# Patch embedding of a vision tower: from fp32 products to three fp32r passes with the weights as the standing operand

### Which function is being tuned?

```python
# x: 64 images x 3 x 224 x 224, float32
patches = x cut into 14 x 14 patches of 16 x 16 x 3      # (64, 196, 768)
h = einsum('bsk,ek->bse', patches, w) + b                # embedding, 128 wide
h = h + attention(layernorm(h))    # 8 heads of 64, causal over the 64 images, at each place
h = h + experts(layernorm(h))      # router, 6 experts of 341, gelu
```

### What does the change do?

The transposed pixels and the embedding's weights are kept as a high part in fp32r and a low part, the difference. The weights become the stationary operand and both tiles' pixels one moving operand of 256 columns, so the product is features x tokens; 18 products of three kinds (high x high, low weights, low pixels) replace 12 fp32 products. The result goes to bank 1, which the values use; ScalarE copies it out, TensorE turns it back with two transposes into half of bank 4, and VectorE adds the bias from there. VectorE makes the low pixels, four subtractions a step, one of them ahead of the residual. The second normalisation is applied a step later, the orders of TensorE, ScalarE and VectorE within a step are changed to fit, the sums for the router are taken in smaller spans, and some filling transposes at the end of the first stage are dropped.

```diff
-        xT = sb("xT", [P, 2, KT, P], at=one)
+        xT_hi = sb("xT_hi", [P, KT, 2, P], F32R, at=one)
+        xT_lo = sb("xT_lo", [P, KT, 2, P], F32R, at=one)
+        hT = sb("hT", [P, 2, P], at=one)
...
-        y_ps, h_ps = bank[7][:, 0:2 * D], bank[7][:, 2 * D:4 * D]
+        hb_ps = bank[4][:, 2 * P:4 * P]
+        y_ps, h_ps = bank[7][:, 0:2 * D], bank[1][:, 0:2 * D]
...
+            def take_h(m):
+                act.wait_ge(proj_ready, m.count(1, 1))
+                until(act, hb_ready, m.count(1, 0))
+                act.activation(hT[:, :, :], h_ps[:, :].rearrange("p (e t) -> p e t", t=P), ACT.Copy).then_inc(hT_done, 1)
...
+                def product(k, w, xs):
+                    return pe.matmul(h_ps[:, :], w[:, k, :], xs[:, k, :, :].rearrange("p e t -> p (e t)"),
+                                     start=(k == 0 and w is tw_hi and xs is xT_hi), stop=(k == KT - 1 and xs is xT_lo))
...
-                        mm = pe.matmul(h_ps[:, e * D:(e + 1) * D], xT[:, e, k, :], twT[:, k, :],
-                                       start=(k == 0), stop=(k == KT - 1))
+                        product(k, tw_hi, xT_hi)
+                for k in range(KT):
+                    product(k, tw_lo, xT_hi)
+                for h in range(HALVES):
+                    pe.wait_ge(xT_lo_done, m.count(4, 2 + h + 1))
+                    for k in range(h * KT // 2, (h + 1) * KT // 2):
+                        mm = product(k, tw_hi, xT_lo)
...
+            def turn_h(m):
+                pe.wait_ge(hT_done, m.count(1, 1))
+                until(pe, h0_done, m.count(2, 0))
+                for e in range(2):
+                    mm = pe.transpose(hb_ps[:, e * P:(e + 1) * P], hT[:, e, :], ident[:, :])
+                mm.then_inc(hb_ready, 1)
...
-                if key.real() and not key.first():
-                    turn_z(key)
+                if emb.real():
+                    turn_x(emb, 1, 0)
+                    turn_x(emb, 1, 1)
                 if prev.real():
                     attend(prev, 0)
                     attend(prev, 1)
-                if emb.real():
-                    turn_x(emb, 1, 0)
-                    turn_x(emb, 1, 1)
+                if key.real() and not key.first():
+                    turn_z(key)
...
                 if n.k == DUOS:
-                    idle_turns(6)
+                    idle_turns(3)
...
+            def split_x(m, e, h):
+                until(dve, proj_ready, m.count(1, 0))
+                dve.wait_ge(xT_done, m.count(4, 2 * e + h + 1))
+                k = slice(3 * h, 3 * h + 3)
+                dve.tensor_tensor(xT_lo[:, k, e, :], xT_ps[e][h][:, 0:3 * P].rearrange("p (k t) -> p k t", t=P),
+                                  xT_hi[:, k, e, :].bitcast(F32), ALU.subtract).then_inc(xT_lo_done, 1)
...
+                if emb.real():
+                    split_x(emb, 0, 0)
+                    if n.real():
+                        apply_mask(n, 0)
+                    split_x(emb, 0, 1)
...
+                if emb.real() and not n.first():
+                    split_x(emb, 1, 0)
                 if prev.real():
                     add_attention(prev, 0)
                     add_attention(prev, 1)
                 if n.real() and not late:
                     sum_and_invert(n, 0)
-                    sum_and_invert(n, 1)
+                if emb.real() and not n.first():
+                    split_x(emb, 1, 1)
```

More of the change, by code:

```diff
@@ L58 @@
 HALVES = 2
-SUMS = GRID
+SUMS = 2 * GRID - 2
+EARLY_SUMS = DUOS - 1 - (SUMS - 2)
 EARLY = 4
@@ L190, in build @@
         tok_bias = sb("tok_bias", [P, D], at=one)
-        twT = sb("twT", [P, KT, D], at=one)
+        tw_hi = sb("tw_hi", [P, KT, D], F32R, at=one)
+        tw_lo = sb("tw_lo", [P, KT, D], F32R, at=one)
         qk_hi = sb("qk_hi", [P, 2, PAIRS, D], F32R, at=one)
@@ L264, in build @@
         xT_ready, xT_done = sem("xT_ready"), sem("xT_done")
-        proj_ready, h0_done = sem("proj_ready"), sem("h0_done")
+        tw_split, xT_lo_done = sem("tw_split"), sem("xT_lo_done")
+        proj_ready, hT_done, hb_ready, h0_done = sem("proj_ready"), sem("hT_done"), sem("hb_ready"), sem("h0_done")
         stats_done = [sem("stats1_done"), sem("stats2_done")]
@@ L600, in _ @@
                 act.wait_ge(prep_pe, i + 1)
-                act.activation(twT[:, 3 * i:3 * i + 3, :], bank[i][:, 0:3 * P].rearrange("p (k e) -> p k e", e=D),
+                act.activation(tw_hi[:, 3 * i:3 * i + 3, :], bank[i][:, 0:3 * P].rearrange("p (k e) -> p k e", e=D),
                                ACT.Copy).then_inc(prep_ev, 1)
@@ L619, in take_x @@
                 act.wait_ge(xT_ready, m.count(4, 2 * e + h + 1))
-                until(act, proj_ready, m.count(2, e - 1))
-                act.activation(xT[:, e, 3 * h:3 * h + 3, :], xT_ps[e][h][:, 0:3 * P].rearrange("p (k t) -> p k t", t=P),
+                until(act, proj_ready, m.count(1, 0))
+                act.activation(xT_hi[:, 3 * h:3 * h + 3, e, :], xT_ps[e][h][:, 0:3 * P].rearrange("p (k t) -> p k t", t=P),
                                ACT.Copy).then_inc(xT_done, 1)
+            def take_h(m):
+                act.wait_ge(proj_ready, m.count(1, 1))
+                until(act, hb_ready, m.count(1, 0))
+                act.activation(hT[:, :, :], h_ps[:, :].rearrange("p (e t) -> p e t", t=P), ACT.Copy).then_inc(hT_done, 1)
             def take_v(n, a):
@@ L685, in step @@
                     exponent(n, 0)
-                if key.real() and not key.first():
-                    take_z(key)
-                if n.real():
-                    exponent(n, 1)
                 if emb.real() and not n.first():
@@ L692, in step @@
                     take_x(emb, 1, 1)
+                if n.real():
+                    exponent(n, 1)
+                if key.real() and not key.first():
+                    take_z(key)
                 if key.first():
@@ L697, in step @@
                     take_z2(last)
+                if emb.real():
+                    take_h(emb)
                 if n.real():
@@ L702, in step @@
                     take_kq(key, 1)
+                if n.k == DUOS - 1:
+                    take_p(n, 1)
                 if emb.first():
@@ L710, in step @@
                     take_kq(key, 3)
-                if n.real():
+                if n.real() and n.k != DUOS - 1:
                     take_p(n, 1)
@@ L816, in _ @@
                 pe.matmul(bank[3][:, :], ident[:, :], mask[:, :, :].rearrange("p h k -> p (h k)"), start=True, stop=True)
-            pe.wait_ge(prep_ev, 2)
+            pe.wait_ge(tw_split, 2)
             def turn_weights(k):
@@ L838, in turn_x @@
                 if e == 0:
-                    until(pe, xT_done, m.count(4, h - 3))
+                    until(pe, xT_lo_done, m.count(4, h - 3))
                     until(pe, kq_done, m.count(4, h - 7))
+                    if h == 1:
+                        until(pe, hT_done, m.count(1, 0))
+                elif m.plus(-3).real():
+                    pe.wait_ge(oT_done, m.count(2, h - 5))
                 for k in range(3):
@@ L845, in turn_x, with project @@
                 mm.then_inc(xT_ready, 1)
[L847 to L852, removed]
+            def project(m):
+                until(pe, hT_done, m.count(1, 0))
+                if m.plus(-2).real():
+                    pe.wait_ge(v_done, m.count(2, -2))
+                else:
+                    pe.wait_ge(xT_lo_done, m.count(4, 2))
+                def product(k, w, xs):
+                    return pe.matmul(h_ps[:, :], w[:, k, :], xs[:, k, :, :].rearrange("p e t -> p (e t)"),
+                                     start=(k == 0 and w is tw_hi and xs is xT_hi), stop=(k == KT - 1 and xs is xT_lo))
                 for h in range(HALVES):
-                    pe.wait_ge(xT_done, m.count(4, 2 * e + h + 1))
+                    pe.wait_ge(xT_done, m.count(4, 2 + h + 1))
                     for k in range(h * KT // 2, (h + 1) * KT // 2):
-                        mm = pe.matmul(h_ps[:, e * D:(e + 1) * D], xT[:, e, k, :], twT[:, k, :],
-                                       start=(k == 0), stop=(k == KT - 1))
-                mm.then_inc(proj_ready, 1)
+                        product(k, tw_hi, xT_hi)
[5 more added lines that the diff above has]
+                        mm = product(k, tw_hi, xT_lo)
+                mm.then_inc(proj_ready, 1)
+            def turn_h(m):
[4 more added lines that the diff above has]
+                mm.then_inc(hb_ready, 1)
             def turn_z(n):
@@ L883, in keys @@
                     pe.wait_ge(prep_lo, 2)
+                if i == 1 and m.plus(1).real():
+                    pe.wait_ge(hT_done, m.count(1, 2))
                 if i < 2 and m.plus(-1).real():
@@ L896, in values @@
                 if n.plus(2).real():
-                    pe.wait_ge(xT_done, n.count(4, a + 9))
+                    pe.wait_ge(xT_lo_done, n.count(4, a + 9))
                 if n.first():
@@ L909, in scores @@
```

(60 more changed lines are left out.)

### What does the profiler show before the change?

One profiled execution on the slowest core, in us unless ns is written; L12 is line 12 of the kernel. 1 busy time (PEld: TensorE's weight loads), 2 busy tenths in 40 slices (PEclk: granted clock), 3 DMA queues, 4 the chain that ended last, 5 costly groups with the idle time before them and its releaser, 6 DMA issues.

```text
span 1004.3 us, 33035 instructions
## 1 busy us (share of the span) xinstructions
PE 989.9 (99%) x12617; PEld 935.2 (93%) x12617; DVE 713.9 (71%) x2229; ACT 708.9 (71%) x1525; POOL 227.0 (23%) x255
## 2 busy tenths in 40 slices
PE   7999999999999999999999999999999999999998
PEld 5899999999999999999999999988999999999997
DVE  2766666666766666676667777766788888888886
ACT  2676676676667667666667766775788888888885
POOL 3322233322223332323333232351000000000000
PEclk9999999999999999999999999999999999999999
DMA  9834424433342433234413430001011111111111
GB/s 175 130 81 96 98 49 94 91 74 65 72 85 52 86 71 78 47 70 86 86 40 78 81 69 12 13 12 29 17 49 49 34 48 48 38 42 48 44 36 52
DMA packets 120898, 63.36 MB, mean 63 GB/s; under 512 B 97179, under 2 KB 120504, under 8 KB 120760
## 3 DMA queue, kind: packets, MB, share of 16 engines
q1 hardware_dynamic: 120360, 60.88, 29.2%
q10 hardware_dynamic: 400, 0.56, 0.2%
HBM read 48.58 MB, written 12.85 MB: 61 GB/s over the span
## 4 chain that ended last, share of the span: by engine, by line
PE 95%; DVE 2%; DMA 1%; ACT 1%; SPq 1%; issue 0%; POOL 0%; DVEq 0%; ACTq 0%
PE bank L856 13%; PE bank L803 10%; PE bank L805 10%; PE bank L804 10%; PE bank L987 8%; PE bank L843 6%; PE s_ps L916 5%; PE bank L944 5%; PE bank L1115 4%; PE bank L929 4%; PE bank L903 3%; PE s_ps L805 2%; PE s_ps L803 2%; PE s_ps L804 2%; PE bank L904 2%; PE bank L905 2%
## 5 line engine op out<-in xcount | busy, mean ns | idle before, releaser
L743 ACT ACTIVATE g<-bank,b_col 128x392 f32<-128x392 f32 x256 | 150.4, 588 | 56.1 <-PE bank L805 46.9
L533 POOL TENSOR_TENSOR sm<-sm,smax 128x512 f32<-128x512 f32 x98 | 100.2, 1042 | 382.0 <-DVE smax L1234 382.0
L1427 DVE TENSOR_TENSOR g_lo<-g,g_hi 128x392 fp32r<-128x392 f32 x192 | 108.5, 565 | 53.1 <-ACT g_hi L751 50.4
L667 ACT ACTIVATE pT<-bank 128x512 f32<-128x512 f32 x98 | 58.4, 596 | 116.8 <-PE bank L929 116.8
L856 PE MATMUL bank<-twT,xT 128*128 128x128 f32 x1176 | 139.5, 275 | 0.3 <-ACT xT L621 0.3
L856 PEld LDWEIGHTS bank<-twT,xT 128*128 128x128 f32 x1176 | 135.2, 192 | 0.7 <-issue 0.7
L645 ACT ACTIVATE qk<-bank 128x512 f32<-128x512 f32 x196 | 113.3, 594 | 12.6 <-PE bank L805 1.5
L540 POOL TENSOR_TENSOR pe_<-pe_,sinv 128x512 f32<-128x512 f32 x98 | 100.1, 1042 | 88.7 <-DVE sinv L1240 88.7
L803 PE MATMUL bank<-zT_hi,qk_hi 128*128 128x256 f32 x392 | 114.8, 293 | 0.7 <-DVE zT_lo L1299 0.7
L805 PE MATMUL bank<-zT_lo,qk_hi 128*128 128x256 f32 x392 | 110.7, 282 | 0.0
L804 PE MATMUL bank<-zT_hi,qk_lo 128*128 128x256 f32 x392 | 110.6, 282 | 0.0
(11 more groups left out here) (163 smaller groups left out, 2358.1 us busy)
## 6 DMA issues: line engine op xcount, KB each, us to landing
xbuf<-in_x SPq DMA_DIRECT2D x78, 448.0 KB, 5.0
h_dram<-h SPq DMA_DIRECT2D x98, 64.0 KB, 2.1
h_in<-h_dram SPq DMA_DIRECT2D x64, 98.0 KB
out<-o_sb SPq DMA_DIRECT2D x63, 98.0 KB
xbuf<-in_x SPq DMA_DIRECT2D x6, 256.0 KB, 6.9
xbuf<-in_x SPq DMA_DIRECT2D x6, 192.0 KB, 6.1
w_raw<-in_L_ffn_W SPq DMA_DIRECT2D x2, 511.5 KB
w_raw<-in_L_ffn_W SPq DMA_DIRECT2D x2, 448.0 KB
```

What stands on the lines that cost most here:

```text
L533: pool.tensor_tensor(sm[:, e, :, :], sm[:, e, :, :], smax[:, e, :].unsqueeze(2).to_broadcast([P, HEADS, IMAGES]), ALU.subtract).then_inc(s ...
L743: act.activation(g[:, ring(j, s, halves, 4), :], bank[ring(j, s, halves, 3)][:, 0:PT], ACT.Gelu, bias=b1_col[:, t:t + 1]).then_inc(gelu_do ...
L1427: dve.tensor_tensor(g_lo[:, b, :], g[:, b, :], g_hi[:, b, :].bitcast(F32), ALU.subtract).then_inc(g_ready, 1)
```

### How long did it take before?

| what | value |
|---|---|
| median of three runs | 1005.09 us (1004.51 to 1007.64) |
| the profiled execution, its own time | 1006.06 us |
| span of the profiled execution | 1004.3 us |
| TensorE busy | 989.9 us, 99% of the span |
| VectorE busy | 713.9 us, 71% |
| ScalarE busy | 708.9 us, 71% |
| GpSimd busy | 227.0 us, 23% |
| embedding products, L856 | 1176 passes, 139.5 us busy, 13% of the chain that ended last |

### What happened to the run time?

The edit cost 0.81% of the run time.

The change made the kernel slower: 1014.33 us (median of 4 runs, 1012.82 to 1015.68) against 1006.31 us on the same chip, a ratio of 1.0081 with a 95% interval of 1.0068 to 1.0094.

The account below looks back on a forecast made before the run. TensorE was taken to bound each step (13.56 us). Saving 2.68 - 2.1 - 0.22, about 0.35 us over 49 steps, 17 us, gave 988; some 5 us waiting and nothing or a microsecond at the ends made 992 us, range 985 to 1004.

Parts of the forecast that it names:

- TensorE sets the time of a step, so its saving counts at full price: In the change's stretch, TensorE is busy 13.56 of a 13.56 us step, so its time counts fully over 49 steps.
- The saving is 0.35 us a step, 17 us in all: TensorE's steady step: 2.68 - 2.1 - 0.22, about 0.35 us saved, 17 us over 49 steps, down to 988.
- The term for the products: Embedding on TensorE: 12 fp32 products taking 2.68 us a step go, 18 fp32r products some 0.115 us apart take 2.1.
- The two transposes back: TensorE turning the embedding's result back: about 0.11 us each, so 0.22 us added a step.
- New waiting of 0.1 us a step, some 5 us, because VectorE is fuller: Steady steps: four added subtractions delay VectorE's mask, maxima and softmax sums; 0.1 us new waiting a step, some 5 us.
- VectorE's busy time: VectorE in a steady step: four subtractions of 0.52 us, 2.1 together, bring it to 11.2 us busy in 13.2.
- The two ends bring nothing or a microsecond: Both ends of the change's stretch: an allowance of nothing or a microsecond.
- The strongest way to the slower side: Steady step: mask, division or normalisation 0.5 us late, step about 13.7 us, kernel about 1012 us; chance of slower 0.12.

### Why was the prediction wrong?

The measured 1014.33 us lies outside 985 to 1004 us and on the other side of the kernel before.

**Main cause.** The change saves TensorE 0.147 us in each undisturbed step, 6.6 us over 45 steps, and pays 17 us for it elsewhere: 4.9 us up to the first scores, where TensorE waits 4.1 us for the low pixels and then runs on half its clock for 3.4 us; 0.7 us in the first step; 8.6 us in the middle, chiefly in 11 gaps in which no semaphore holds TensorE and it has, by the regularity of their places, no instructions; and 3.0 us in the last two steps, where it waits 2.5 us for a normalisation and then runs on half its clock. The end of the kernel gives 0.8 us back. With the normalisation put early again in one step, the second pixel load moved ahead, and the low pixels of the second duo made ahead of the first normalisation, the same embedding took 1004.52 us against 1006.72 for the kernel before, ratio 0.9981 (0.9971 to 0.9991). So with these orders around it the embedding is no longer a loss. That the embedding itself makes it faster isn't shown: in the two traces that run is still 0.5 us behind at the last scores, and its lead arises behind them, where the trace of the kernel before has 3.4 us at half clock and this one none.

Point by point:

- *TensorE sets the time of a step, so its saving counts at full price.* Held: an undisturbed step fell from 13.57 to 13.42 us.
- *The saving is 0.35 us a step, 17 us in all.* The sign was right and the size was not: 0.147 us. The term for the products was 2.68 - 2.1, that is 0.58 us, and measured 0.42. The products come 0.120 us apart, not 0.115, so that 18 take 2.16 us; and the turn of the probabilities behind the last product starts only when GpSimd's division ends (411.68 us, the turn at 411.74), some 0.1 us later than the products would let it. The two transposes back cost 0.23 us, as forecast, and 0.04 us more were lost at the turn of the probabilities.
- *New waiting of 0.1 us a step, some 5 us, because VectorE is fuller.* About 0.1 us of waiting for the division is there, and the step closes, although VectorE's busy time in it came to 12.3 us and not to 11.2: beside the subtractions the second normalisation grew to 1.32 us next to GpSimd, and a sum for the router takes 0.60 us. But the 8.6 us lost in the middle are of another kind, which the forecast did not have: gaps without a semaphore, all at one place in a block of 256 records, which point to instructions of TensorE that arrive late. If TensorE needs 1.3 us behind the arrival of a block of instructions, the kernel before had only 0.1 to 0.25 us to spare in eight steps, and this change shortens the steps and has the store of the residual, and with it the second pixel load, 0.4 us later in them.
- *The two ends bring nothing or a microsecond.* This is the step that failed most: they cost 8.6 us. The change has the second normalisation a step later, and in the last but one step it stood behind the softmax sums; putting it ahead of the masks there alone gave 1010.06 us, 4.3 less, of which 2.8 lie in the last two steps. At the start no steps overlap, and the longer way (low pixels, copy, turn back) lies bare; two reorderings for one duo gave 3.5 us, of which 1.3 in the traces are a stretch at half clock that went.
- *The strongest way to the slower side is a VectorE chain that no longer closes in a step, 1012 us.* The time is near, the mechanism is not: VectorE's 12.66 us in a stretch of 13.76 close, and 34 of the 45 steps carry no such gap.

**What stays open.** What makes the blocks of instructions late. The second pixel load is a part: moved ahead, it brought 3.9 us, 1010.47. It is not all: issued 0.7 us later in the kernel before, it made three small gaps and no loss in the time (1005.66 us, ratio 0.9989), and with it moved ahead late packets still came while the DMA engines were idle. That the request waits for VectorE's packed pixels was tried by packing earlier; the packing slowed down beside GpSimd and the kernel took 1015.15 us, which decides nothing. That TensorE lacks instructions in these gaps rests on the trace's regularity; no run took the fetching itself away. Whether the kernel before would gain from the earlier load too was not tried, nor where the 1.5 us left at the start come from.

### What carries over to other kernels?

A saving per step is worth its number only in the steady steps: price the first and the last step of a software pipeline by themselves, since an operand that needs one more engine lies bare there, and an operation moved by one step meets another order of work at the end. Where TensorE runs many short instructions from a long unrolled program, look at the waits that no semaphore ends, and count where in the instruction stream they fall: the same place modulo the block speaks for instructions that are late. The kernel before, with a margin reckoned at 0.1 to 0.25 us, showed none of it; the change, with its steps 0.15 us shorter, did.

### What did the runs show of the hardware?

- TensorE's instructions come in packets of 16,384 bytes, one for each 256 of its records. In its quickest stretch (64 score passes in 0.98 us) such a block lasts little over 2 us, while a packet takes 0.9 to 1.6 us and TensorE goes on 1.2 to 1.5 us after its end.
- A wait can cost TensorE more than itself, but not each time. Behind one of 2.46 us the change's trace has 3.2 us at the 1.2 GHz level, while in the run that packed earlier the same wait left the clock at 1.00, and the last two steps were 1.5 us shorter. Behind the 3.37 us at the start the change's trace has the low level too, and that of the run with only the normalisation moved has not (first scores at 34.87 and 33.53 us).
- VectorE's copies from SBUF to SBUF slow down beside GpSimd: 0.67 us for one of 128x384 with GpSimd's division running, 0.28 us without. The change's second normalisation took 0.66 us for one tile of 128x128 beside GpSimd's subtraction, and the first one 0.30 us without it.
- The first 128x256 product behind a transpose looks longer than it is. Six such products behind two transposes are recorded over 0.80 us (409.39 to 410.19) and the next six over 0.72, but from the first transpose to the seventh product it is 0.93 us (409.26 to 410.19), which is two transposes at 0.11 and six products at 0.12: the first one's start is only recorded early.
